# Layer 0's first sweep in an order of its own, with some tile sums on TensorE and the degree scaling on ScalarE

## The chip, the cores and the metric

The kernel runs on one core of a Trainium2 chip. The metric is the device time of one execution in microseconds (us). Before the change three executions took 1262.98, 1265.69 and 1265.24 us, median 1265.24 us.

## What is computed

An input x (4096 x 128) and a dense adjacency matrix adj (4096 x 4096, fp32, 64 MB) go through four graph layers. Each layer adds its output to x, and each takes h = relu(layer_norm(x)) as its input. Cut to what matters:

```python
h = relu(layernorm(x))
rowsum = adj.sum(axis=1)
d = rsqrt(rowsum + 1e-6)
out = (adj * d[:, None] * d[None, :]) @ (h @ W + b)      # layer 0
x = x + relu(batch_norm(out, gamma, beta))
h = relu(layernorm(x)); x1 = silu((adj @ h) @ W1 + b1)   # layer 1
x = x + silu((adj @ x1) @ W1 + b1)
...                                                      # layer 2: weights exp(-(1/adj - 1/mu)^2 / (2 sigma^2)) where adj < 0.5
...                                                      # layer 3: like layer 0, with adj + 1 on the diagonal
```

In layer 0 the row sums of adj must be known before the support rows (h @ W + b) of a panel can be scaled, and so before any product with that panel can begin.

## The kernel before, in words

The adjacency matrix is cut into 64 tiles of 512 x 512 (1 MB each), stored transposed: tile (i, j) holds the 512 rows of panel i against the 512 columns of panel j, as four blocks of 128 partitions. A *product* (i, j) is four fp32 matmuls (L1060): the stationary operand is a 128 x 128 block of the scaled support of panel j, the moving one a 128 x 512 block of the tile, and the sum goes to a PSUM bank of panel i. In the trace each fp32 matmul is two records, so a product is 8 records.

A `Planner` writes out one list of steps; each engine walks this list in order and runs its own part of each step, with semaphore waits written by hand. So the order of the steps is the order of every engine's queue. SyncE (SP) issues the tile loads in this order too, each behind the waits for its slot: there are nine tile slots, and a tenth in layer 0 (the third buffer of `weights`).

Layer 0 has two sweeps over adj. The **first sweep** (`rows` in `sweeps`, L94) visits all 64 tiles, row by row. Each visit is a `row_add` (L872 to L890): VectorE adds the tile to an accumulator of row i (128 x 2048, in `recips`). Behind the eighth tile of the row, two more adds bring the four blocks to one (L888, L889). Tiles at or below the diagonal, and three just above it (`early_layer0`), are also multiplied in this sweep: 39 of the 64 products. They go into `chain` groups. The rest, 25 products, are made in the **second sweep** into `main` groups, with the tiles loaded again.

When row i has been added up, a "degree" panel begins (`STAGES`, L78):
- *fold*: TensorE multiplies the row accumulator by a column of ones (L1100, four matmuls with one column each, 8 records); VectorE copies the sums out of a small PSUM bank and adds 1e-6 (L894, L895); GpSimd takes the power -0.5 (L676), multiplies the support of the panel by it (L682, 128 x 512) and makes a diagonal matrix of it (L687).
- *degree_row*, five ticks later: TensorE multiplies a matrix of ones by this diagonal (L1106), and ScalarE copies it (L743). It scales the rows of the output later on.

The input of a panel has four stages (`STAGES[IN]`): *norm* (statistics on VectorE, L826 to L836; power and shift on GpSimd, L666 and L670, for which two slots exist), *scale* (four ScalarE activations, L753), *transpose* (TensorE L1083, ScalarE's copy L736) and *support* (TensorE L1034 and L1092, ScalarE's copy L740). When panel i starts is set by `SUPPORTS_AT` (L48), in ticks of the sweep. x is loaded in two parts: 0.5 MB ahead of all tiles, 1.5 MB at visit 11 (L631). Products whose tile is in a slot wait in a list `late` and come out when the operand is due or when they have been held for `HOLD` or `LONG_HOLD` visits (`run_due`, L235). The order inside a row is visible in the trace as fold i, one product, then the first product that needs the operand of panel i.

After layer 0's last product (i = 6, j = 7) comes the batch norm, which needs all of the output: nothing of layer 1 starts ahead of it.

The lines that matter here:

```python
48  SUPPORTS_AT = (0, 0, 11, 12, 25, 34, 39, 46)
...
77      IN: [(0, "norm"), (1, "scale"), (3, "transpose"), (4, "support")],
78      "degree": [(0, "fold"), (5, "degree_row")],
...
86  MAKES = {("degree", "fold"): (L0, 3), ...
...
682                      nc.gpsimd.tensor_tensor(operand_of[L0][:, blocks, :], support0[:, blocks, :], d, ALU.mult)\
```

Of the kernel before, what the change touches and what calls it, by code (L numbers as in the profile page):

```python
# [27 lines left out]
P = 128  # L28
# [12 lines left out]
MAIN_BANKS, CHAIN_BANKS, SMALL_BANKS = 3, 2, 3  # L41
IN, L0, L1A, L1B, L2, L3 = "input", 0, 1, 2, 3, 4
# [5 lines left out]
SUPPORTS_AT = (0, 0, 11, 12, 25, 34, 39, 46)  # L48
# [11 lines left out]
HOLD = 7  # L60
LONG_HOLD = 16
X_REST_AT = 11
# [7 lines left out]
def early_layer0(i, j):  # L70
# [6 lines left out]
    IN: [(0, "norm"), (1, "scale"), (3, "transpose"), (4, "support")],  # L77
    "degree": [(0, "fold"), (5, "degree_row")],  # L78
# [7 lines left out]
MAKES = {("degree", "fold"): (L0, 3), ("batch_norm", "scale"): (L1A, 2), (L1A, "dense"): (L1B, 2),  # L86
# [3 lines left out]
def sweeps():  # L90
# [3 lines left out]
    rows = [(i, j, False, j <= i or early_layer0(i, j)) for i in up for j in fresh_last(i, range(NP - 1, i, -1)) + [i]]  # L94
# [13 lines left out]
class Step:  # L108


    def __init__(self, kind, layer=None, i=0, j=0, visit=None, k=None, e=None, bank=None, bank_uses=0, bank_free=None,
                 first=False, last=False, operand=None, products=0, ready=None, stages=None,
                 norm=None, ev=None, ev_free=0, rows=None, rows_free=0, ht=None, ht_free=0, ht_e=None,
                 support=None, diag_free=0, acc_free=0, chain_count=0, main_count=0, n=None):
# [13 lines left out]
        self.diag_free, self.acc_free = diag_free, acc_free  # L128
# [4 lines left out]
class Planner:  # L133
    def __init__(self):
        self.steps, self.visits = [], []
        self.tick = 0
        self.count = dict.fromkeys(["product", "main", "chain", "small", "norm", "first_norms", "result"], 0)
        self.readers = {"ev": [], "rows": [], "ht": []}
        self.open = []
        self.late = []  # L140
        self.made_by, self.due, self.made = {}, {}, {}
        self.silu_norms = []
        self.summing_rows = False
        self.groups, self.bank_user = {}, {}
        self.size = {}
# [18 lines left out]
    def stage(self, panel):  # L164
# [53 lines left out]
        elif what == "fold":  # L218
            self.made["fold", i] = self.small("fold", i=i, support=self.made["support", i],
                                              diag_free=self.made.get(("degree_row", i - 1), -1) + 1).e  # L220
            made_by = ("pool", i)
        elif what == "degree_row":
            panel.e = self.small("degree_row", i=i).e
            self.made["degree_row", i] = panel.e
# [9 lines left out]

    def run_due(self):  # L235
# [6 lines left out]
        kept = [t for t in self.late if t[0] <= len(self.visits) - (LONG_HOLD if t[3] > t[2] and t[1] == L0 else HOLD)]  # L242
# [126 lines left out]
    def tile_loads(self):  # L369

        first, last = {}, {}
        for v in self.visits:
            v.k = v.radial = v.added = 0
        for t, s in enumerate(self.steps):
            uses_tile = s.kind in ("row_add", "radial_seed", "radial_newton", "radial_mask", "add_ones") or s.kind == "product" and s.layer != L2
# [5 lines left out]
            elif s.kind == "row_add":  # L381

                v.added = s.visit + (1 if s.n else 2)
                if s.n == 1:
                    last[s.visit - 1] = t
# [28 lines left out]
    def run(self):  # L414
# [5 lines left out]
        for n, (main, chain, tiles) in enumerate(all_sweeps):  # L420
            if main == L1A:
                self.layer0_visits = len(self.visits)
            if chain == L0:
                for i in range(NP):

                    self.begin(IN, i, SUPPORTS_AT[i])
# [7 lines left out]
            self.summing_rows = chain == L0  # L434
            self.run_due()
            for i, j, m, ch in tiles:
                if (main, i, j) == (L0, 2, NP - 1):

                    self.emit("layer3_degrees", e=self.made["fold", NP - 1])
                v = len(self.visits)  # L440
                self.visits.append(Step("visit", i=i, j=j))
                if chain == L0:
                    self.emit("row_add", visit=v, i=i, n=v % NP, last=v % NP == NP - 1,
                              acc_free=self.made.get(("fold", i - 2), -1) + 1)
                    if j == i:
                        self.begin("degree", i, self.tick)
                if m:
                    self.product(v, main, i, j, "main")
                if ch:
                    if self.due.get((chain, j), 1 << 30) <= self.tick and not self.summing_rows:  # L450
# [3 lines left out]
                if chain == L0:  # L454
                    self.tick += 1
# [9 lines left out]
def graph_layers_kernel(nc, x_in, adj_in, w0, b0, gamma, beta, w1, b1, w2, b2, mu, sigma, w3, b3, out):  # L465
# [5 lines left out]
    with ExitStack() as ctx:  # L471
# [23 lines left out]
        diag = sb("diag", [P, B, P])  # L495
# [22 lines left out]
        ln_var = sb("ln_var", [P, 2, B])  # L518
        ln_negmean = sb("ln_negmean", [P, 2, B])
        ln_rstd = sb("ln_rstd", [P, 2, B])  # L520
        ln_scale = sb("ln_scale", [P, B])
        ln_shift = sb("ln_shift", [P, 2, B])
# [11 lines left out]
        small = [psum(f"small_{b}") for b in range(SMALL_BANKS)]  # L534

# [17 lines left out]
        rows_added = sem("rows_added")  # L553
        blocks_added = sem("blocks_added")
# [71 lines left out]
        def _(sp):  # L626
            sp.dma_start(x[:, 0:2 * B, :], x_in[:, 0:2 * B, :]).then_inc(x_loaded[0], 16)
            for s in steps:
                if s.kind == "load":
                    v = visits[s.visit]  # L630
                    if s.visit == X_REST_AT:  # L631
                        sp.dma_start(x[:, 2 * B:NBLK, :], x_in[:, 2 * B:NBLK, :]).then_inc(x_loaded[1], 16)
                    if v.before is not None:
# [4 lines left out]
                        if old.added:  # L638
                            sp.wait_ge(rows_added, old.added)
                        if old.radial:  # L640
# [10 lines left out]
        def _(pool):  # L651
# [9 lines left out]
            for s in steps:  # L661
                if s.kind == "norm":
                    h = s.norm % 2
# [8 lines left out]
                elif s.kind == "fold":  # L672
                    blocks = slice(B * s.i, B * s.i + B)

                    wait_taken(pool, s.e)
                    nc.gpsimd.tensor_tensor(d0[:, blocks], deg_in[:, blocks], minus_half[:, 0:B], ALU.pow)\  # L676
                        .then_inc(degree_ready, 1)
                    pool.wait_ge(degree_ready, s.i + 1)

                    wait_taken(pool, s.support)  # L680
                    d = d0[:, blocks].unsqueeze(2).broadcast_to([P, B, P])
                    nc.gpsimd.tensor_tensor(operand_of[L0][:, blocks, :], support0[:, blocks, :], d, ALU.mult)\  # L682
                        .then_inc(operand0_ready, 1)
                    if s.i:

                        pool.wait_ge(small_done, s.diag_free)
                    nc.gpsimd.tensor_tensor(diag[:, :, :], ident[:, :].unsqueeze(1).broadcast_to([P, B, P]), d,  # L687
                                            ALU.mult).then_inc(diag_ready, 1)
# [17 lines left out]
        def _(act):  # L706
# [15 lines left out]
            for s in steps:  # L722
# [15 lines left out]
                elif s.kind == "support":  # L738
                    to = support0 if s.layer == IN else operand_of[L2]
                    nc.scalar.activation(to[:, blocks, :], by_block(small[s.bank][:, :]), ACT.Copy)\  # L740
                        .then_inc(small_taken[s.bank], 1)
                elif s.kind == "degree_row":
                    nc.scalar.activation(degree_rows[:, s.i, :], small[s.bank][:, :], ACT.Copy)\  # L743
                        .then_inc(small_taken[s.bank], 1)
                elif s.kind == "scale":

                    h = s.norm % 2
# [61 lines left out]
        def _(dve):  # L809
# [11 lines left out]
            def layer_norm(s, to):  # L821

                h = s.norm % 2
# [7 lines left out]
                if s.layer in (IN, "batch_norm"):  # L831

                    if s.norm >= 2:
                        dve.wait_ge(normed, s.norm - 1)
# [6 lines left out]
                then(nc.vector.tensor_tensor(scratch[:, h, :, :], xs, over_blocks(ln_mv[:, :, 0]), ALU.subtract))  # L841
# [5 lines left out]
                nc.vector.scalar_tensor_tensor(out=to, in0=scratch[:, h, :, :], scalar=0.0, in1=over_blocks(scale),  # L847
# [19 lines left out]
            dve.wait_ge(first_consts_loaded, 32)  # L867
            split_bias(0)
            dve.wait_ge(x_loaded[0], 16)
            for s in steps:  # L870
                blocks = slice(B * s.i, B * s.i + B)
                if s.kind == "row_add":  # L872
# [3 lines left out]
                    if s.n == 1:  # L876

                        if s.i >= 2:
                            dve.wait_ge(small_done, s.acc_free)
                        before = tile_of(s.visit - 1)  # L880
                        nc.vector.tensor_tensor(acc, before, tile, ALU.add).then_inc(rows_added, 2)  # L881
                    elif s.n:
                        dve.wait_ge(rows_added, s.visit)
                        nc.vector.tensor_tensor(acc, acc, tile, ALU.add).then_inc(rows_added, 1)  # L884
                    if s.last:

                        dve.wait_ge(rows_added, s.visit + 1)
# [3 lines left out]
                elif s.kind == "fold":  # L891
                    dve.wait_ge(small_done, s.e + 1)
                    sums = small[s.bank][:, 0:B]
                    nc.vector.tensor_copy(row_sum[:, blocks], sums)  # L894
# [252 lines left out]
```

## Time and profile before

| | |
|---|---|
| runs shown | 1262.98, 1265.24, 1265.69 us |
| span of the profiled execution, first to last instruction | 1260.2 us |
| what the three runs have more than this span | 2.8 to 5.5 us |
| PE (TensorE matmul) busy | 1196.4 us, 95% of the span |
| VectorE (DVE), ScalarE (ACT), GpSimd (POOL) busy | 740.6, 621.1, 145.2 us |
| layer 0's products, first to last | 39.1 to 308.5 us |
| first product of layer 1 | 320.3 us |

The profiler's page gives the span of its execution, 1260.2 us, and no further time for it; the three runs were timed apart. PE is busy nearly all of the time, but the first two of 40 slices of the span (31.5 us each) show 2 and 6 tenths. DMA is at 9 to 10 tenths of its engines in the first slices, at 417 to 425 GB/s from 12 us on.

### The profile page before, as it was taken

Reading aid. Unit: us, or ns where it says so; the run is one execution under the profiler, and the core shown is the slowest. Engines: PE = TensorE matmul, PEld = TensorE weight load, DVE = VectorE, ACT = ScalarE, POOL = GpSimd, SP = SyncE. Lnnn points to the kernel's source line nnn. Section 1 sums busy time; section 2 is a strip of 40 time slices with the busy share of each in tenths; the row PEclk is TensorE's granted clock in tenths of the full one; section 3 lists DMA queues with packets and bytes.
Section 4 is the critical chain, followed back from the end, with each engine's and each line's share of the span. In section 5 each row is a group of like instructions: output and inputs, shape, how many; then the busy total and the mean of one; then the engine's idle time right before and its main releaser. Section 6 shows DMA issues by size and latency. Waiting matters only on the chain.

```text
span 1260.2 us, 8861 instructions
## 1 busy us (share of the span) xinstructions
PE 1196.4 (95%) x3124; PEld 553.0 (44%) x3124; DVE 740.6 (59%) x816; ACT 621.1 (49%) x445; POOL 145.2 (12%) x92
## 2 busy tenths in 40 slices
PE   2689999998899999999999999999999999999998
PEld 1344444444444444444444444444444444444444
DVE  7899665123776666577546467776367666741123
ACT  2112000000888787797755778887427485810000
POOL 2554232010410000000001000000110000000000
PEclk9999999999999999999999999999999999999999
DMA  9998987787388798487788544554765755648871
GB/s 368 422 408 344 350 319 282 287 306 256 102 339 325 300 341 326 179 321 267 275 346 346 202 164 172 195 200 167 277 227 229 300 206 228 217 170 302 307 271 33
DMA packets 50950, 336.38 MB, mean 267 GB/s; under 512 B 5584, under 2 KB 10204, under 8 KB 10332
## 3 DMA queue, kind: packets, MB, share of 16 engines
q1 hardware_dynamic: 41616, 303.06, 64.0%
q10 hardware_dynamic: 9292, 32.78, 6.5%
q8 instruction: 25, 0.41, 0.1%
q14 instruction: 17, 0.14, 0.0%
HBM read 303.31 MB, written 32.51 MB: 266 GB/s over the span
## 4 chain that ended last, share of the span: by engine, by line
PE 86%; DVE 4%; issue 3%; POOL 3%; DMA 2%; ACT 1%; SPq 0%; DVEq 0%; POOLq 0%; ACTq 0%
PE main L1060 52%; PE chain L1060 28%; PE small L1069 2%; DMA tiles<-in_adj_dram 2%; PE small L1092 1%; POOL d L676 1%; DVE recips L884 1%; POOL ln_rstd L666 1%; POOL operand_b L682 1%; DVE weights L1007 1%; PE small L1077 1%; DVE weights L1000 1%; DVE recips L881 1%; PE small L1034 1%; PE small L1100 0%
## 5 line engine op out<-in xcount | busy, mean ns | idle before, releaser
L1060 PE MATMUL main<-tiles,operand_b 128*128 128x512 f32 x792 | 347.4, 592 | 1.1 <-POOL operand_b L682 1.1
L1060 PE MATMUL chain<-tiles,operand_b 128*128 128x512 f32 x688 | 313.8, 602 | 16.6 <-POOL operand_b L682 16.6
L1060 PE MATMUL main<-tiles,operand_a 128*128 128x512 f32 x512 | 227.0, 596 | 3.5 <-issue 3.5
L1060 PEld LDWEIGHTS main<-tiles,operand_b 128*128 128x128 f32 x792 | 148.4, 190 | 178.4 <-issue 178.4
L1060 PEld LDWEIGHTS chain<-tiles,operand_b 128*128 128x128 f32 x688 | 131.7, 193 | 182.1 <-issue 182.1
L1000 DVE TENSOR_TENSOR weights<-tiles,recips 128x2048 f32<-128x2048 f32 x64 | 147.1, 2298 | 108.9 <-ACT recips L790 82.6
L1007 DVE SCALAR_TENSOR_TENSOR weights<-tiles,recips 128x2048 f32<-128x2048 f32 x64 | 148.1, 2314 | 81.9 <-ACT recips L799 81.9
L798 ACT ACTIVATE recips<-recips,radial 128x2048 f32<-128x2048 f32 x64 | 127.9, 1999 | 76.7 <-DVE recips L1002 72.2
L1060 PEld LDWEIGHTS main<-tiles,operand_a 128*128 128x128 f32 x512 | 96.9, 191 | 121.1 <-issue 121.1
L1002 DVE SCALAR_TENSOR_TENSOR recips<-weights,recips 128x2048 f32<-128x2048 f32 x64 | 146.7, 2292 | 2.2
L789 ACT ACTIVATE recips<-tiles,tiny 128x2048 f32<-128x2048 f32 x64 | 127.6, 1993 | 32.2 <-DVE weights L1007 31.4
L799 ACT ACTIVATE recips<-recips,radial 128x2048 f32<-128x2048 f32 x64 | 128.2, 2003 | 2.1
L1060 PE MATMUL main<-weights,operand_a 128*128 128x512 f32 x288 | 128.4, 592 | 0.7 <-issue 0.7
L790 ACT ACTIVATE recips<-recips 128x2048 f32<-128x2048 f32 x64 | 122.3, 1911 | 2.0
L884 DVE TENSOR_TENSOR recips<-recips,tiles 128x2048 f32<-128x2048 f32 x44 | 104.7, 2380 | 4.8 <-DMA tiles<-in_adj_dram 1.1
L731 ACT ACTIVATE partial<-chain 128x512 f32<-128x512 f32 x28 | 16.5, 589 | 176.3 <-PE chain L1060 176.1
L666 POOL TENSOR_TENSOR ln_rstd<-ln_var,minus_half 128x4 f32<-128x4 f32 x32 | 56.0, 1751 | 393.0 <-DVE ln_var L839 355.8
L1060 PE MATMUL chain<-weights,operand_a 128*128 128x512 f32 x224 | 100.4, 592 | 0.0
L1060 PEld LDWEIGHTS main<-weights,operand_a 128*128 128x128 f32 x288 | 54.1, 190 | 65.9 <-issue 65.9
L1060 PEld LDWEIGHTS chain<-weights,operand_a 128*128 128x128 f32 x224 | 42.2, 190 | 51.7 <-issue 51.4
L947 DVE TENSOR_TENSOR sums_t<-main,partial 128x512 f32<-128x512 f32 x21 | 14.5, 689 | 85.0 <-PE main L1060 85.0
L701 POOL TENSOR_SCALAR_AFFINE_SELECT weights<-weights 128x2048 f32<-128x2048 f32 x8 | 15.4, 1920 | 381.4 <-DVE weights L1007 381.4
(99 smaller groups left out, 582.1 us busy)
## 6 DMA issues: line engine op xcount, KB each, us to landing
tiles<-in_adj_dram SPq DMA_DIRECT2D x249, 1024.0 KB, 5.2
kept_weights<-weights ACTq DMA_DIRECT2D x29, 1024.0 KB, 7.5
weights<-kept_weights SPq DMA_DIRECT2D x29, 1024.0 KB, 4.8
weights<-in_adj_dram SPq DMA_DIRECT2D x9, 1024.0 KB, 5.8
out_dram<-scratch ACTq DMA_DIRECT2D x8, 256.0 KB, 2.3
x<-in_x_dram SPq DMA_DIRECT2D x1, 1536.0 KB, 23.5
x<-in_x_dram SPq DMA_DIRECT2D x1, 512.0 KB, 5.0
w_sb<-in_L_gnn_W_dram ACTq DMA_DIRECT2D x3, 64.0 KB
```

What stands on the lines that cost most here:

```text
L666: nc.gpsimd.tensor_tensor(ln_rstd[:, h, :], ln_var[:, h, :], minus_half[:, 0:B], ALU.pow)\
L731: nc.scalar.activation(partial[:, s.i, :], banks[s.bank][:, :], ACT.Copy)\
L789: then(nc.scalar.activation(y, tile_of(s.visit), ACT.Ln, bias=tiny[:, 0:1]))
L790: nc.scalar.activation(y, y, ACT.Exp, scale=-1.0).then_inc(recip_seeded, 1)
L798: then(nc.scalar.activation(y, y, ACT.Square, bias=radial[:, 2:3]))
L799: nc.scalar.activation(y, y, ACT.Exp, scale=radial[:, 4:5]).then_inc(exp_done, 1)
L884: nc.vector.tensor_tensor(acc, acc, tile, ALU.add).then_inc(rows_added, 1)
L1000: then(nc.vector.tensor_tensor(t, tile_of(s.visit), y, ALU.mult))
L1002: nc.vector.scalar_tensor_tensor(out=flat(y), in0=flat(t), scalar=2.0, in1=flat(y), op0=ALU.subtract, op1=ALU.mult).then_inc(recip_done, 1)
L1007: nc.vector.scalar_tensor_tensor(out=weights[:, s.n % S_SLOTS, :, :], in0=tile_of(s.visit), scalar=CUTOFF, in1=recips[:, s.m % Y_SLOTS, :, ...
L1060: last = nc.tensor.matmul(bank[:, :], operand_of[s.layer][:, B * s.j + b, :], moving[:, b, :], start=s.first and b == 0, stop=s.last and b ...
L1069: last = nc.tensor.matmul(small[s.bank][:, b * P:b * P + P], sums_t[:, s.ev % 2, b * P:b * P + P], w_sb[:, 3 if s.layer == L3 else 1, :], ...
```

## The change

The first sweep gets a function of its own, `first_sweep`, which writes out the order of the steps. In it:
- **x and norms first.** SP issues both parts of x ahead of all tiles. The statistics of all eight panels come on VectorE ahead of its first row add (`LN_SLOTS` = 8 slots for them), the splitting of the bias behind the first two. Scales, transposes and supports are then placed by hand: in row 0 the transposes 0 to 3 and the supports 0 to 2, in row 1 the transposes 4 to 7 and the supports 3 to 7.
- **Raw folds.** The tiles at positions 0, 1, 6 and 7 of row 0 and at position 7 of rows 1 and 2 aren't added by VectorE. TensorE sums each with 16 matmuls of one column, with a 128 x 128 block of the tile as the stationary operand, straight into a PSUM bank (`ROW_SUMS_BANK`) where the folds of all rows add up too.
- **Degrees through ScalarE.** ScalarE reads the sums out of PSUM (two activations of 128 x 4), GpSimd takes the power alone, ScalarE scales the support (four activations of 128 x 128, one semaphore step each, so that the first matmul waits for one block) and makes the diagonal (four more). The diagonal has two buffers, in `silu`.
- **Order of products.** Row 0: none. Row 1: product (0,0) behind the second tile's add, (1,0) behind the fourth. From row 2 on: (i,0), (i-1,i-1), in rows 2 to 4 (i-2,i-1), then (i,1) and so on, with degree_row i-1 as the fourth item, spread over the eight visits. Fold i is emitted in the last visit of row i; in rows 1 to 5 one product, (i+1,0), lies between it and the first product that needs the operand of panel i.
- Row 1 visits tile (1,0) first. Degree row 7 and product (7,7) come behind main product (0,4) of the second sweep.

```diff
+ROW_SUMS_BANK = ("main", 1)
-SUPPORTS_AT = (0, 0, 11, 12, 25, 34, 39, 46)
+LAST_ROW_AFTER = (L0, 0, 4)
+RAW_FOLDS = {0: (0, 1, 6, 7), 1: (7,), 2: (7,)}
+FIRST_ROWS = (" ".join(f"norm {i}" for i in range(8)),
+              "scale 0 scale 1 transpose 0", "transpose 1 scale 2 support 0", "transpose 2 scale 3 support 1",
+              "transpose 3 scale 4 support 2", "", "", "")
+SECOND_ROWS = ("transpose 4 scale 5 support 3", "product 0 0", "transpose 5 scale 6 support 4 transpose 6 scale 7",
+               "product 1 0", "support 5 transpose 7 support 6", "support 7", "degree_row 0", "")
+LN_SLOTS = 8
...
+    def first_sweep(self, rows):
...
+                todo = [f"product {i} 0", f"product {i - 1} {i - 1}"]
+                todo += [f"product {i - 2} {i - 1}"] if early_layer0(i - 2, i - 1) else []
+                todo += [f"product {i} {j}" for j in range(1, i)]
+                todo.insert(3, f"degree_row {i - 1}")
+                orders, given = [], 0
+                for n in range(NP):
+                    upto = -(-(n + 1) * len(todo) // NP) if n < NP - 1 else len(todo)
+                    upto = upto if n >= NP - 2 else min(upto, len(todo) - 1)
+                    orders.append(" ".join(todo[given:upto]))
+                    given = upto
...
+                if n in raw:
+                    folds_of_row.append(self.emit("raw_fold", visit=v, i=i, n=folds))
...
+                if n == NP - 1:
+                    folds_of_row.append(self.emit("fold", i=i, n=folds))
...
+                    self.emit("degrees", i=i, n=folds_of_row[-1].n, support=self.made["support", i],
+                              diag_free=self.made.get(("degree_row", i - 2), -1) + 1)
+                    self.made_by[L0, i] = ("scaled", i)
+                run(orders[n])
...
             sp.dma_start(x[:, 0:2 * B, :], x_in[:, 0:2 * B, :]).then_inc(x_loaded[0], 16)
+            sp.dma_start(x[:, 2 * B:NBLK, :], x_in[:, 2 * B:NBLK, :]).then_inc(x_loaded[1], 16)
...
-                    if s.visit == X_REST_AT:
-                        sp.dma_start(x[:, 2 * B:NBLK, :], x_in[:, 2 * B:NBLK, :]).then_inc(x_loaded[1], 16)
...
-                    nc.gpsimd.tensor_tensor(operand_of[L0][:, blocks, :], support0[:, blocks, :], d, ALU.mult)\
-                        .then_inc(operand0_ready, 1)
...
+                elif s.kind == "degrees":
+                    act.wait_ge(folds_done, s.n + 1)
+                    nc.scalar.activation(deg_in[:, blocks], row_sums[:, blocks], ACT.Copy, bias=DEG_EPS)
+                    nc.scalar.activation(row_sum[:, blocks], row_sums[:, blocks], ACT.Copy).then_inc(sums_read, 1)
+                    wait_taken(act, s.support)
+                    act.wait_ge(degree_ready, s.i + 1)
+                    for n in range(B * s.i, B * s.i + B):
+                        nc.scalar.activation(operand_of[L0][:, n, :], support0[:, n, :], ACT.Copy, scale=d0[:, n:n + 1])\
+                            .then_inc(operand0_ready, 1)
...
+                    for b in range(B):
+                        last = nc.scalar.activation(diag[:, s.i % 2, b, :], ident[:, :], ACT.Copy,
+                                                    scale=d0[:, B * s.i + b:B * s.i + b + 1])
+                    last.then_inc(diag_ready, 1)
...
+                elif s.kind == "raw_fold":
+                    wait_loaded(pe, s.visit)
+                    for b in range(B):
+                        for k in range(B):
+                            last = nc.tensor.matmul(row_sums[:, B * s.i + b:B * s.i + b + 1],
+                                                    tile_of(s.visit)[:, k, b * P:b * P + P], ones[:, 0:1],
+                                                    start=s.first and b == k == 0, stop=s.last and b == k == B - 1)
+                    last.then_inc(folds_done, 1)
```

## Rows read from the trace of the kernel before

**Rows 1.** The page: busy time and share of PE, weight loads, and the others.
```profile
PE 1196.4 (95%) x3124; PEld 553.0 (44%) x3124; DVE 740.6 (59%) x816; ACT 621.1 (49%) x445; POOL 145.2 (12%) x92
```

**Rows 2.** Busy time by stretch: PE, PEld, DVE, ACT, POOL, then clock, DMA share, GB/s.
```profile
0.00:20.00 20.00, 2.72 (x10) 1.58 (x10) 12.83 (x33) 5.54 (x11) 6.82 (x14) 1.00 0.90 338
20.00:40.00 20.00, 7.26 (x27) 5.89 (x27) 16.89 (x19) 1.31 (x3) 6.34 (x3) 1.00 1.01 422
...
120.00:140.00 20.00, 17.59 (x50) 8.25 (x49) 15.62 (x10) 1.55 (x3) 8.42 (x3) 0.91 0.84 336
```

**Rows 3.** Waits of PE, 0 to 310 us: us in total, times, longest.
```profile
PE small L1083 <- ACT rows L753: 19.6, 3, 15.0
PE chain L1060 <- POOL operand_b L682: 16.6, 6, 5.9
...
PE small L1092 <- ACT rows_t L736: 3.2, 4, 2.0
PE main L1060 <- POOL operand_b L682: 1.1, 1, 1.1
```

**Rows 4.** Instructions in order of time, 0 to 45 us: start, us, engine, line.
```profile
8.68 0.85 DVE L826 BATCH_NORM_STATS2 ln_stats<-x 128x6 f32<-128x128 f32 x4
...
10.51 1.03 POOL L666 TENSOR_TENSOR ln_rstd<-ln_var,minus_half 128x4 f32<-128x4 f32 x1 [8.81 <-DVE ln_var L836]
...
11.89 2.29 DVE L881 TENSOR_TENSOR recips<-tiles 128x2048 f32<-128x2048 f32 x1
...
12.03 3.02 POOL L666 TENSOR_TENSOR ln_rstd<-ln_var,minus_half 128x4 f32<-128x4 f32 x1 [0.21 <-DVE ln_var L836]
13.19 1.65 ACT L753 ACTIVATE rows<-x,ln_shift,ln_rstd 128x128 f32<-128x128 f32 x4
...
19.52 0.60 ACT L736 ACTIVATE rows_t<-small 128x512 f32<-128x512 f32 x1 [0.72 <-PE small L1083]
22.49 1.78 PEld L1092 LDWEIGHTS small<-w_sb,rows_t 128*128 128x128 f32 x8 [0.44 <-issue]
...
26.97 2.29 DVE L884 TENSOR_TENSOR recips<-recips,tiles 128x2048 f32<-128x2048 f32 x1 [0.19 <-DMA tiles<-in_adj_dram]
...
31.39 1.84 PE L1100 MATMUL small<-ones,recips 128*128 128x1 f32 x8 [6.83 <-DVE recips L889]
...
39.14 5.97 PE L1060 MATMUL chain<-tiles,operand_b 128*128 128x512 f32 x8 [5.91 <-POOL operand_b L682]
```

**Rows 5.** PE alone in order of time, 95 to 309 us.
```profile
95.11 0.60 PE L1083 MATMUL small<-ident,rows 128*128 128x128 f32 x4
...
96.45 1.16 PE L1092 MATMUL small<-w_sb,rows_t 128*128 128x128 f32 x8 [0.42 <-ACT rows_t L736]
97.44 3.60 PE L1060 MATMUL chain<-tiles,operand_b 128*128 128x512 f32 x8
...
128.69 0.95 PE L1100 MATMUL small<-ones,recips 128*128 128x1 f32 x8
...
129.50 3.68 PE L1060 MATMUL chain<-tiles,operand_b 128*128 128x512 f32 x8
135.59 8.80 PE L1060 MATMUL chain<-tiles,operand_b 128*128 128x512 f32 x16 [2.41 <-POOL operand_b L682]
...
287.79 20.76 PE L1060 MATMUL main<-tiles,operand_b 128*128 128x512 f32 x48
308.49 0.48 PE L1111 MATMUL small<-biases,ones 1*128 1x128 f32 x2
```

**Rows 6.** One line's instructions, L676 (GpSimd's power for the degrees): min/median/max ns.
```profile
L676 POOL TENSOR_TENSOR d<-deg_in,minus_half x8: 1007/3026/3029, 33.6 to 218.7; 128x4 f32<-128x4 f32 x8
```

**Rows 7.** Around one degree chain, 129 to 134 us: VectorE and GpSimd.
```profile
129.86 2.29 DVE L881 TENSOR_TENSOR recips<-tiles 128x2048 f32<-128x2048 f32 x1
129.99 3.03 POOL L676 TENSOR_TENSOR d<-deg_in,minus_half 128x4 f32<-128x4 f32 x1 [15.72 <-DVE deg_in L895]
...
133.09 2.35 POOL L682 TENSOR_TENSOR operand_b<-operand_a,d 128x512 f32<-128x512 f32 x1
```

More of the change, by code:

```diff
@@ L76 @@
 STAGES = {
-    IN: [(0, "norm"), (1, "scale"), (3, "transpose"), (4, "support")],
-    "degree": [(0, "fold"), (5, "degree_row")],
+    IN: [(0, "norm"), (0, "scale"), (0, "transpose"), (0, "support")],
     "batch_norm": [(0, "bn_apply"), (2, "untranspose"), (2, "norm"), (3, "scale")],
@@ L84 @@
 }
-MAKES = {("degree", "fold"): (L0, 3), ("batch_norm", "scale"): (L1A, 2), (L1A, "dense"): (L1B, 2),
+MAKES = {("batch_norm", "scale"): (L1A, 2), (L1A, "dense"): (L1B, 2),
          (L1B, "support"): (L2, 2), (L2, "norm"): (L3, 1)}
@@ L217, in stage @@
                 self.made["support", i] = s.e
[L218 to L224, printed above, removed]
         if (layer, what) in MAKES:
@@ L233, in begin, with run @@
         return panel
+    def first_sweep(self, rows):
+        inputs = [Step("panel", layer=IN, i=i, stages=list(STAGES[IN])) for i in range(NP)]
+        visit_of = {}
+        def run(orders):
+            words = orders.split()
+            while words:
+                what, i = words.pop(0), int(words.pop(0))
+                if what == "product":
+                    j = int(words.pop(0))
+                    self.product(visit_of[i, j], L0, i, j, "chain")
+                elif what == "degree_row":
+                    self.made["degree_row", i] = self.small("degree_row", i=i).e
+                else:
+                    assert inputs[i].stages[0][1] == what, (what, i)
+                    self.stage(inputs[i])
+        folds = 0
+        for i in range(NP):
+            if i < 2:
+                orders = (FIRST_ROWS, SECOND_ROWS)[i]
+            else:
+                todo = [f"product {i} 0", f"product {i - 1} {i - 1}"]
[8 more added lines that the diff above has]
+                    given = upto
+            raw, adds = RAW_FOLDS.get(i, ()), 0
+            folds_of_row = []
+            for n, (_, j, _, _) in enumerate(rows[NP * i:NP * i + NP]):
+                v = len(self.visits)
+                self.visits.append(Step("visit", i=i, j=j))
+                visit_of[i, j] = v
+                if n in raw:
+                    folds_of_row.append(self.emit("raw_fold", visit=v, i=i, n=folds))
+                    folds += 1
+                else:
+                    s = self.emit("row_add", visit=v, i=i, n=adds, last=adds == NP - len(raw) - 1)
+                    s.before, s.free_fold = self.row_visit if adds else None, self.made.get(("fold", i - 2), -1) + 1
+                    self.row_visit = v
+                    adds += 1
+                    self.row_adds += adds > 1
+                    s.adds = self.row_adds
+                if n == NP - 1:
+                    folds_of_row.append(self.emit("fold", i=i, n=folds))
+                    self.made["fold", i] = folds
+                    folds += 1
+                    folds_of_row[0].first, folds_of_row[-1].last = True, True
+                    self.emit("degrees", i=i, n=folds_of_row[-1].n, support=self.made["support", i],
+                              diag_free=self.made.get(("degree_row", i - 2), -1) + 1)
+                    self.made_by[L0, i] = ("scaled", i)
+                run(orders[n])
+        self.last_row = visit_of[NP - 1, NP - 1]
@@ L423, in run @@
             if chain == L0:
-                for i in range(NP):
-                    self.begin(IN, i, SUPPORTS_AT[i])
+                self.first_sweep(tiles)
+                continue
             if main == L1A:
@@ L1054, in _ @@
                     group, evacuations = s.bank_free
+                    if s.first and s.bank == ROW_SUMS_BANK:
+                        pe.wait_ge(sums_read, NP)
                     if s.first and evacuations:
```

116 lines of the change are left out of this document (53 added, 63 removed).

## The prediction

> **What bounds the kernel now.** The page comes first: PE is busy for 1196 of 1260 us [rows 1]. Where PE has a queue of ready work, a microsecond is won only by removing PE's work or its idle time. The stretches of 20 us say where that idle time lies: 2.7 and 7.3 us busy in the first two, and after that small holes [rows 2]. In these stretches DMA moves 422 GB/s at a share of 1.01 of its engines, so row 0 arrives as fast as it can. The list of PE's waits over layer 0 then names the releasers [rows 3]: GpSimd's scaled support, 17.7 us in seven waits, of which 5.9 us are the one ahead of the first product, so 11.8 us in six later ones; ScalarE's scaled rows, 19.6 us, of which 15.0 are the start and 2.3 lie between the first two transposes of the kernel, so 2.3 us after the first product; ScalarE's transposed rows, 3.2 us. Last, the order in time. The first product starts at 39.14 us [rows 4]. From there to 308.5 us PE goes through 64 products and the small work, and the batch norm behind them needs all of it [rows 5]. So what the change gives is how much earlier that last product ends; everything behind it keeps its order and moves as a block.
>
> Two levels of PE's clock are in the rows. Warm, a product starts 3.43 us after the one before (six from 287.79 to about 308.4) [rows 5]; the first one, at 1.2 GHz for most of its length, shows 5.97 us [rows 4]. The weight loads of a support stand 1.78/8 = 0.22 us apart at 22.49 us, and the first fold takes 1.84 us for its 8 records [rows 4]; the same fold at 128.69 us is followed by a product 0.81 us later [rows 5]. So early small work runs at the 1.2 GHz level, although the clock column of the stretches shows 1.00 there [rows 2], and I go by the durations.
>
> **Term 1, the start of the products.** The second part of x, three quarters of 2 MB or 1.57 million bytes, at 422 GB/s [rows 2], now stands ahead of the tiles: 3.7 us. The add that waited for the eighth tile of row 0 started at 26.97 us [rows 4], so this tile now lands at 30.7, the seventh 2.5 us earlier, the first at about 13.1. VectorE: two norms take 11.89 - 8.68 = 3.2 us, so eight take 12.8; with the bias split they end at about 21, and the three adds (2.3 each) and the two short ones at 30. That hides behind the tiles. GpSimd's power takes 1.03 us beside the statistics but 3.02 beside a row add [rows 4]; the norms are now ahead of all adds, so eight take about 10 us, hidden.
> PE has four raw sums of 32 records. At the folds' rates one costs 4 x 0.81 = 3.3 us warm and 4 x 1.84 = 7.1 us cold (its first record hidden). Whether streams of weight loads with one column each raise the clock, no row shows. I take that they do after some 5 us: raw sum one runs from 13.1 to 19.2, two to 22.5. Then transposes 0 to 3 and supports 0 to 2 alternate with ScalarE (copy 0.6, scale 1.65 [rows 4], transpose 0.5): some 2.9 us a round, to 31.0. Raw sums three and four end at 37.6, the fold at 38.4. The bounds: 35.5 if PE did not wait for ScalarE, 53.9 if all of it is cold. Then the degree chain: two tiny ScalarE activations, GpSimd's power, one 128 x 128 activation. Tiny activations aren't in the trace: VectorE's like ones are 0.15, a 128 x 128 one 0.4 (1.65/4); I take 0.3. The power is 1.0 to 3.0 [rows 6]. It was 3.0 in the median because VectorE started an add 0.13 us ahead of it, and it ended 0.8 us behind that add [rows 7]; now the two engines are out of step, so I take the middle, 2.0. With the semaphores: 3.2 us (2.3 to 4.7). The first product starts at 41.6: **+2.5 us**. The fold of row 0 waits for PE now, not for VectorE.
> The Trainium skill (SBUF — State Buffer, Terms) says that VectorE and GpSimd take the shared port pair exclusively, for a full instruction. The trace agrees, 3.02 against 1.03 us [rows 4]; by that rule each power could wait out one add at most if it gets the port in the next gap, which gives the 3.0 again.
>
> **Term 2, the first product's cold part.** It lost about 2 us at 39.14; with PE nearly busy ahead of it I take half: **-1.0** (bounds 0 and -2).
>
> **Term 3, the degree gaps.** Before, the operand came 135.59 - 129.50 = 6.1 us behind the fold, with 3.4 covered by a product: 2.41 idle [rows 5]; in all 11.8. ScalarE now scales a first block of 128 in 0.4 instead of GpSimd's 2.35 [rows 7], and VectorE does not stop for the fold. A chain of 2.3 to 4.7 behind a cover of 3.43 leaves 0 to 1.3, I take 0.3 for each of six: 1.8. **-10.0** (bounds -11.8 and -4.0). ScalarE stays about 3.5 us longer for the operand and the diagonal; queued behind it are the evacuation of a chain bank and, in row 1, copies and scales (term 5).
>
> **Term 4, the clock behind the gaps.** The product pair at 135.59 shows 8.80 us where a warm one takes 3.43 + 3.60 = 7.03, 1.77 more, and the stretch has a mean clock of 0.91 [rows 2, 5]; it happened twice in these gaps: -3.5. The raw sums of rows 1 and 2 may look like idleness and bring one back: **-1.8** net (bounds -3.5 and +3.5).
>
> **Term 5, supports.** A panel's transpose and support take 97.44 - 95.11 less 0.42 idle = 1.9 us [rows 5]. Before, six panels came behind the first product, 11.4 us; now three transposes and four supports (transpose 4 and support 3 fill the first degree chain), 7.1: **-4.3**. Their waits were 2.3 + 3.2 = 5.5 us [rows 3]. In row 1 the scales 5 and 6 now stand behind ScalarE's degree step, and PE is to wait about 1.8 and 1.2 us for them, and some tenths: 3.5. **-2.0**.
>
> **Term 6, raw sums of rows 1 and 2.** New work on PE, warm: 2 x 3.3 = **+6.6** (7.1 each if cold). Folds, degree rows and products keep their number. Product (7,7) and degree row 7 go into the second sweep, where PE has other work on both sides: 0.
>
> **The sum**: 2.5 - 1.0 - 10.0 - 1.8 - 4.3 - 2.0 + 6.6 = **-10.0 us**; span 1250, layer 0's last product ending at about 298.5. The median run lies 5.0 us above the span shown, so 1255. That PE, not DMA, ends each row: row 3's last tile lands at 13.1 - 2.5 + 32 x 2.49 = 90 us, and with the adds its fold could run at 95, while PE reaches it near 101; later rows give PE 20 us of products and more for 20 us of tiles.
>
> **Rivals.**
> *A, the raw sums stay at the low clock (slower).* For: two supports nearly back to back left PE at the low level: the second, at 22.49 us, still has its loads 0.22 apart, as the fold at 31.39 has [rows 4]; a raw sum has one column where those have 128. Against: a raw sum has no hole at all, and weights go into the array all through it. Place: PE in row 0. The raw sums end at 20.2 and 27.3, transposes and supports at 37.8, the other two at 52.0, the fold at 53.9, the chain at 57.1. The start is then 18.0 later instead of 2.5, term 2 is 0, and term 4 loses 1.7: -10.0 + 15.5 + 1.0 + 1.7 = +8.2, 1273 us. It decides once over 10 us of the four sums' 28 are not won back, that is where the clock rises only behind the second of them.
> The Trainium skill (TensorE: Matmul & The Clock Gate, "What's actually happening") has the clock released by sustained activity of PE; by that rule the sum is mine if loading weights is activity, and A's if not.
> *B, the degree chain hardly shortens.* VectorE's adds now come without a pause, and each power takes its full 3.0 [rows 6]: gaps of 1.1 instead of 0.3, and the first start 1 us later: -10.0 + 4.8 + 1 = -4.2, 1261 us.
> *C, the order gives nothing.* PE starves for tiles, because slots come free later (raw tiles, and tiles held for products): what is saved behind gaps is waited for at L1060 from DMA. Against: 417 to 422 GB/s is needed only in the first rows. About 1265 us.
>
> **Chances.** Forecast 0.58, A 0.20, B 0.15, C 0.07. My own case spans 1249 to 1260 from the bounds of terms 1 to 4. The range takes in B and C and the nearer part of A: 1247 to 1271. A measurement of this kernel can tell 0.2% (2.5 us) from no change. Faster by more: nearly all of the forecast and of B, 0.72; within it 0.08; slower 0.20.
>
> **What would show it.** Right: the first product near 41.6 us, weight loads of raw sums 0.1 us apart from the second on, holes of at most 1 us ahead of the first product with a new operand in rows 2 to 6, powers between 1.0 and 3.0, the last product of layer 0 ending near 298. Wrong: loads 0.22 apart in all four raw sums and a start near 57 (A); gaps of 1 us and more with powers all at 3.0 (B); PE waiting at L1060 for DMA (C). The distance from layer 0's last product to the end of the span should stay at 952 us; if it does not, the cause is outside the first sweep.

## The result, and the profile after

Four runs with the change took 1258.36, 1258.39, 1259.89 and 1260.73 us, median 1259.14, against 1265.21 before: ratio 0.996, 95% interval 0.9947 to 0.9974. That is 6.1 us (0.4%) faster; 10 were forecast. The time lies in the range, but the way to it is not the forecast's: the start of the products came 9 us later than I had it, and other terms paid for that.

PE in order of time, to be read against [rows 4, 5]. L1171 is a raw sum (32 records a tile), L1162 the fold, L1122 a product, L1145 and L1154 transpose and support.

```profile
12.60 13.79 PE L1171 MATMUL main<-ones,tiles 128*128 128x1 f32 x64 [12.60 <-DMA tiles<-in_adj_dram]
26.25 1.95 PE L1145 MATMUL small<-ident,rows 128*128 128x128 f32 x8
...
34.78 1.16 PE L1154 MATMUL small<-w_sb,rows_t 128*128 128x128 f32 x8
35.78 10.13 PE L1171 MATMUL main<-ones,tiles 128*128 128x1 f32 x64
45.77 1.85 PE L1162 MATMUL main<-ones,recips 128*128 128x1 f32 x8
...
50.90 4.80 PE L1122 MATMUL chain<-tiles,operand_b 128*128 128x512 f32 x8
55.53 0.60 PE L1145 MATMUL small<-ident,rows 128*128 128x128 f32 x4
...
58.91 3.60 PE L1122 MATMUL chain<-tiles,operand_b 128*128 128x512 f32 x8
62.44 0.39 PE L1090 MATMUL small<-bias_parts,bf_ones 3*128 3x512 bf16 x1
...
67.00 1.02 PE L1178 MATMUL small<-silu,ones 128*128 128x512 f32 x2
67.86 4.53 PE L1171 MATMUL main<-ones,tiles 128*128 128x1 f32 x32
72.25 1.85 PE L1162 MATMUL main<-ones,recips 128*128 128x1 f32 x8
73.96 5.28 PE L1122 MATMUL main<-weights,operand_b 128*128 128x512 f32 x8
79.08 7.03 PE L1122 MATMUL chain<-tiles,operand_b 128*128 128x512 f32 x16
...
90.24 3.63 PE L1171 MATMUL main<-ones,tiles 128*128 128x1 f32 x32
93.73 1.37 PE L1162 MATMUL main<-ones,recips 128*128 128x1 f32 x8
94.95 6.72 PE L1122 MATMUL chain<-weights,operand_b 128*128 128x512 f32 x8
101.51 3.60 PE L1122 MATMUL main<-tiles,operand_b 128*128 128x512 f32 x8
...
306.92 0.48 PE L1183 MATMUL small<-biases,ones 1*128 1x128 f32 x2
```

The first two raw sums take 13.8 us, 0.21 us a record: by these durations the 1.2 GHz level to the end, though the clock column of that stretch shows 1.00, as it does for the early work before the change. Small matmuls of 128 columns then bring the clock up (the support at 34.78 takes 1.16 us, as a warm one). The third raw sum starts warm, but in the course of these two the clock falls: 10.1 us for both, and the fold behind them takes 1.85 us like the cold one before the change [rows 4]. The same happens in rows 1 and 2, where the product behind the fold pays as well (5.1 and 6.6 us from start to start instead of 3.43).

The stretches of the same kernel (columns as in [rows 2]: PE, PEld, DVE, ACT, POOL, clock, DMA share, GB/s):

```profile
12.60:26.20 13.60, 13.60 (x64) 13.60 (x65) 12.81 (x58) 0.88 (x3) 10.52 (x12) 1.00 1.02 419
...
35.70:45.80 10.10, 10.10 (x68) 10.10 (x66) 8.36 (x4) 1.48 (x4) 0.00 (x0) 0.70 1.01 418
45.80:53.30 7.50, 7.50 (x25) 5.35 (x26) 7.04 (x5) 3.57 (x13) 1.91 (x1) 0.50 0.81 336
67.80:74.00 6.20, 6.20 (x42) 6.14 (x40) 4.74 (x3) 0.60 (x1) 0.00 (x0) 0.71 1.02 431
90.20:94.30 4.10, 4.10 (x38) 4.06 (x37) 3.77 (x3) 0.00 (x0) 0.00 (x0) 1.00 1.02 432
94.30:101.10 6.80, 6.80 (x13) 3.19 (x13) 6.41 (x3) 2.69 (x10) 1.69 (x1) 0.50 0.72 302
```

PE is busy without a hole in the last five, and the granted clock is 1.00 in one of them and 0.70, 0.50, 0.71 and 0.50 in the others. So here the busy share of PE doesn't tell whether its clock holds. PE's waits of 0 to 310 us are down to two groups:

```profile
PE main L1171 <- DMA tiles<-in_adj_dram: 12.6, 1, 12.6
PE small L1145 <- ACT rows L818: 1.2, 2, 0.9
```

Against [rows 3]: no wait at all for a scaled operand. The power on GpSimd, L735 (min/median/max ns), against [rows 6]:

```profile
L735 POOL TENSOR_TENSOR d<-deg_in,minus_half x8: 1006/1984/3131, 48.0 to 213.7; 128x4 f32<-128x4 f32 x8
```

### The profile page after: what moved, and what is told of

Read it like the earlier page. It is cut to its first block, busy times and chain, and to the rows that moved or that the text cites. A ratio compares the mean times of both kernels' runs of the same rounds, so it can differ in the third digit from the quotient of the medians.

```text
span 1259.0 us, 9271 instructions
## 1 busy us (share of the span) xinstructions
PE 1228.9 (98%) x3316; PEld 588.2 (47%) x3316; DVE 717.8 (57%) x794; ACT 641.9 (51%) x525; POOL 90.9 (7%) x76
## 4 chain that ended last, share of the span: by engine, by line
PE 94%; DVE 2%; ACT 1%; DMA 1%; issue 1%; SPq 0%; POOL 0%; DVEq 0%; ACTq 0%
PE main L1122 54%; PE chain L1122 32%; PE main L1171 3%; PE small L1131 2%; PE small L1154 1%; DMA tiles<-in_adj_dram 1%; PE small L1145 1%; PE small L1090 1%; PE main L1162 1%; DVE weights L1065 1%; PE small L1139 1%; DVE weights L1058 1%; PE small L1178 1%; DVE recips L1060 0%; ACT recips L854 0%
## 5 line engine op out<-in xcount | busy, mean ns | idle before, releaser
L1122 PE MATMUL main<-tiles,operand_b 128*128 128x512 f32 x784 | 343.5, 592 | 0.0
L1122 PE MATMUL chain<-tiles,operand_b 128*128 128x512 f32 x688 | 308.1, 594 | 0.0
L1122 PE MATMUL main<-tiles,operand_a 128*128 128x512 f32 x512 | 227.5, 597 | 3.5 <-issue 3.5
L1122 PEld LDWEIGHTS main<-tiles,operand_b 128*128 128x128 f32 x784 | 147.2, 190 | 176.8 <-issue 176.8
L1122 PEld LDWEIGHTS chain<-tiles,operand_b 128*128 128x128 f32 x688 | 130.7, 191 | 162.0 <-issue 160.4
L1122 PEld LDWEIGHTS main<-tiles,operand_a 128*128 128x128 f32 x512 | 97.1, 192 | 121.4 <-issue 121.4
L1122 PE MATMUL main<-weights,operand_a 128*128 128x512 f32 x288 | 128.4, 592 | 0.7 <-issue 0.7
L1122 PE MATMUL chain<-weights,operand_a 128*128 128x512 f32 x224 | 100.4, 592 | 0.0
L946 DVE TENSOR_TENSOR recips<-recips,tiles 128x2048 f32<-128x2048 f32 x39 | 89.4, 2292 | 11.3 <-DMA tiles<-in_adj_dram 10.2
L1122 PEld LDWEIGHTS main<-weights,operand_a 128*128 128x128 f32 x288 | 54.1, 190 | 66.0 <-issue 65.9
L725 POOL TENSOR_TENSOR ln_rstd<-ln_var,minus_half 128x4 f32<-128x4 f32 x32 | 46.1, 1441 | 389.3 <-DVE ln_var L904 355.8
L1122 PEld LDWEIGHTS chain<-weights,operand_a 128*128 128x128 f32 x224 | 42.3, 190 | 51.7 <-issue 51.4
L825 ACT ACTIVATE sums_t<-partial,bn_affine 128x512 f32<-128x512 f32 x8 | 6.3, 804 | 81.4 <-DVE bn_affine L986 79.0
```

Of the source, the lines that this page charges most:

```text
L725: nc.gpsimd.tensor_tensor(ln_rstd[:, h, :], ln_var[:, h, :], minus_half[:, 0:B], ALU.pow)\
L1122: last = nc.tensor.matmul(bank[:, :], operand_of[s.layer][:, B * s.j + b, :], moving[:, b, :], start=s.first and b == 0, stop=s.last and b ...
```

## The experiments

All but the last, a second profile of the kernel before, start from the changed kernel. Each ratio is against the kernel before on the same chip, with its 95% interval. Theory T came from the profile after: raw sums cost PE time at the low level, and pull the clock down for what follows. Rival R: the order of the small steps and ScalarE's copies set the start.

**No raw sums.**

```diff
-RAW_FOLDS = {0: (0, 1, 6, 7), 1: (7,), 2: (7,)}
+RAW_FOLDS = {}
```

> No raw sums at all; VectorE adds all eight tiles of every row. Theory T (raw sums cost PE time at the 1.2 GHz level and also pull the clock down for what follows): VectorE finishes row 0 near 21.1 + 7 x 2.3 + 1.9 = 39 us, the first product starts near 44 instead of 50.9 (-7), and rows 1 and 2 lose two raw sums (6.9 us) and the low clock around them (7.1 us): about 1259 - 21 = 1238 us. Rival R (the late start comes from the order of transposes, supports and ScalarE's copies, and the low clock from waits of PE): the start stays near 50 and only the 6.9 us of raw sums go: about 1252 us.

Median 1248.61 us, ratio 0.9868 (0.9841 to 0.9894): about 10 us better than the change, half of what T had. The start is at 51.63 us, not 44. In VectorE's order of time the reason stands in its first row; the changed kernel's first row stands ahead of it:

```profile
5.76 0.87 DVE L891 BATCH_NORM_STATS2 ln_stats<-x 128x6 f32<-128x128 f32 x4 [5.76 <-DMA x<-in_x_dram]
...
12.45 0.87 DVE L891 BATCH_NORM_STATS2 ln_stats<-x 128x6 f32<-128x128 f32 x4 [12.45 <-DMA tiles<-in_adj_dram]
...
44.47 1.22 DVE L950 TENSOR_TENSOR recips<-recips 128x1024 f32<-128x1024 f32 x1
```

The norms are ordered behind visit 0. With that visit a raw fold, VectorE has nothing to wait for; as a row add it waits for the tile before it may begin the norms, 12.45 instead of 5.76 us. So raw sum 0 does a second thing, which I had not seen: it lets the norms start. PE's fold then waits 17.4 us for VectorE. What T says of rows 1 and 2 holds: from 60 to 290 us the stretch shows a clock of 1.00 and PE busy for 228.9 of 230 us.

**Raw sums only where VectorE is busy with norms.**

```diff
+RAW_FOLDS = {0: (0, 1)}
```

> Raw sums only for the first two tiles of row 0, while VectorE makes the norms. T: VectorE adds tiles up to the last one, which lands near 30.7, and is done near 35; the fold follows the supports at 36 at the high level, the first product starts near 40 (-11), and rows 1 and 2 are as in the run without raw sums (-14): about 1234 us. R: start near 50, about 1252 us.

Median 1243.19, ratio 0.9826 (0.9801 to 0.9851). The first product starts at 39.75 us, as T had it; R would have it near 50 and is out. The total is 9 us short of T, because now PE is early enough to starve in row 2:

```profile
35.55 0.95 PE L1162 MATMUL main<-ones,recips 128*128 128x1 f32 x8
...
39.75 3.67 PE L1122 MATMUL chain<-tiles,operand_b 128*128 128x512 f32 x8 [1.10 <-ACT operand_b L798]
...
69.75 3.70 PE L1122 MATMUL main<-tiles,operand_b 128*128 128x512 f32 x8 [1.37 <-DMA tiles<-in_adj_dram]
76.55 1.87 PE L1162 MATMUL main<-ones,recips 128*128 128x1 f32 x8 [3.10 <-DVE recips L951]
78.28 5.84 PE L1122 MATMUL chain<-weights,operand_b 128*128 128x512 f32 x8
```

VectorE itself waited for a tile there. Behind the wait of 3.1 us the clock is low: 1.87 us for the fold and 5.7 for the product. (The wide version with the same raw sums, below, has the same 3.1 us and no low clock behind it.)

**Raw sums in row 0 only.**

```diff
+RAW_FOLDS = {0: (0, 1, 6, 7)}
```

> Raw sums in row 0 as in the change, none in rows 1 and 2. T: the start stays at 50.9, no low clock after the first product but for its own start; 6.9 + 7.1 us less: about 1245 us. R: the low clock in rows 1 and 2 comes from elsewhere and stays, 6.9 us less: about 1252 us.

Median 1249.07, ratio 0.9873 (0.985 to 0.9896), between T's 1245 us and R's 1252. So the trace has to decide:

```profile
52.16 4.77 PE L1122 MATMUL chain<-tiles,operand_b 128*128 128x512 f32 x8
...
294.90 0.48 PE L1183 MATMUL small<-biases,ones 1*128 1x128 f32 x2
```

The first product starts at 52.16 us and layer 0's last one ends 12.0 us ahead of the change's (294.90 against 306.92), 13.3 counted from the start. From 60 to 290 us the clock is 1.00, where the change had 0.97, and no wait for a scaled operand has come back. So the low clock of rows 1 and 2 came with their raw sums, as T has it, and the two cost near 13 us, of which 6.9 is their own warm time.

**The same weight loads, 128 columns instead of one.** The weight loads are the same; each sum is made 128 times over. Two things come along that the lines below don't show: the folds multiply by 128 columns too, and PE waits ahead of a row's first sum until ScalarE has read the row before. In the run without raw sums and in the one with raw sums in row 0 only the folds had one column each (8 records), and the clock was still 1.00 from 60 to 290 us, so the folds alone don't explain what follows.

```diff
-        row_sums = banks[ROW_SUMS_BANK][:, 0:NBLK]
+        row_sums = banks[ROW_SUMS_BANK][:, :]
...
-                            last = nc.tensor.matmul(row_sums[:, B * s.i + b:B * s.i + b + 1],
-                                                    tile_of(s.visit)[:, k, b * P:b * P + P], ones[:, 0:1],
+                            last = nc.tensor.matmul(row_sums[:, b * P:b * P + P],
+                                                    tile_of(s.visit)[:, k, b * P:b * P + P], ones[:, :],
```

> The change as it is, but every raw sum and fold multiplies by 128 columns of ones instead of one (the bank then holds 128 equal columns per block, and ScalarE reads one of each). The weight loads are the same. T with the clause that columns streamed, not weights loaded, hold the clock up: raw sums at the 2.4 GHz level after the first few us, records 0.11 apart, the first product near 42 (-9), no low clock in rows 1 and 2 (-7): about 1243 us. If weight loads and columns count alike, or if the low level has another cause: no change, about 1259 us with loads still 0.21 apart in the first two raw sums.

Median 1244.83, ratio 0.984 (0.9817 to 0.9863): 14 us better than the change for doing more. PE in order of time (L1175 is the raw sum):

```profile
12.74 8.88 PE L1175 MATMUL main<-ones,tiles 128*128 128x128 f32 x64 [12.74 <-DMA tiles<-in_adj_dram]
...
29.66 7.31 PE L1175 MATMUL main<-ones,tiles 128*128 128x128 f32 x64
...
40.22 3.67 PE L1122 MATMUL chain<-tiles,operand_b 128*128 128x512 f32 x8 [0.51 <-ACT operand_b L798]
...
56.63 3.73 PE L1175 MATMUL main<-ones,tiles 128*128 128x128 f32 x32
60.20 1.06 PE L1164 MATMUL main<-ones,recips 128*128 128x128 f32 x8
61.09 3.60 PE L1122 MATMUL main<-weights,operand_b 128*128 128x512 f32 x8
```

8.9 us for the first two raw sums instead of 13.8, 7.3 instead of 10.1 for the next two, and no low clock behind any of them (it is 1.00 from 60 to 290 us); the first product at 40.22. The number of weight loads and the busy share are the same in both kernels, and once the clock is high so is the pace: 3.57 us from start to start for a raw sum of 128 columns, 3.49 for one of a single column. What differs is the columns streamed: in the run with 128 of them the clock came up and held, in the one with a single column it did not.

**GpSimd scales the support again.**

```diff
-                    for n in range(B * s.i, B * s.i + B):
-                        nc.scalar.activation(operand_of[L0][:, n, :], support0[:, n, :], ACT.Copy, scale=d0[:, n:n + 1])\
-                            .then_inc(operand0_ready, 1)
...
+                    nc.gpsimd.tensor_tensor(operand_of[L0][:, blocks, :], support0[:, blocks, :], d, ALU.mult)\
+                        .then_inc(operand0_ready, 1)
```

> The change, but GpSimd multiplies the support by the power again in one instruction of 128 x 512 (as before the change); ScalarE keeps the sums and the diagonal. If ScalarE's scaling is what closed the waits ahead of the first product with a new operand: a chain of about 0.4 + 2 to 3 + 1 to 2.4 = 4 to 6 us behind a product of 3.43, so waits of 1 to 2.4 us in rows 2 to 6 and sometimes a low clock behind them, 1266 to 1273 us. If the order of products or the free-running VectorE closed them: within 2 us of the change, 1259.

Median 1268.23, ratio 1.0022 (1.0008 to 1.0035), where the change has 0.996: all of its gain is gone. PE's waits (0 to 290 us) come back, though not as many as before the change:

```profile
PE chain L1123 <- POOL operand_b L740: 4.9, 4, 2.3
```
```profile
53.20 5.14 PE L1123 MATMUL chain<-tiles,operand_b 128*128 128x512 f32 x8 [1.37 <-POOL operand_b L740]
...
170.26 7.10 PE L1123 MATMUL chain<-tiles,operand_b 128*128 128x512 f32 x16 [2.30 <-POOL operand_b L740]
...
317.24 1.94 PE L1140 MATMUL small<-ident,sums_t 128*128 128x128 f32 x8 [4.52 <-ACT sums_t L826]
```

In the profiled execution the first transpose of the batch norm starts at 317.24 instead of 312.04 us: 5.2 us, by size about these waits. The ratios lie 0.6% apart, 8 us; its ten runs spread from 1265.36 to 1271.16, so what the rest is one profile doesn't show. The median is in the expected range, though only two waits of over 1 us came back behind the start. Of the 4.9 us, 1.37 lie ahead of the first product, so 3.5 are to be set against the 11.8 us of gaps before the change: under a third of the closed gaps is shown to be ScalarE's scaling. In rows 1 and 2 no wait came back, but there the product behind the fold is itself slow (5.3 and 5.1 us) and covers more of the chain. The rest comes with the other parts (VectorE not stopping for the fold, two products behind fold 6), which were not tried apart.

**Wide sums, fewer of them.** Two versions that join what had paid, with raw sums for tiles 0, 1, 6, 7 of row 0, and for tiles 0 and 1 only.

> 128 columns of ones as in the run before (1244.8 us), and raw sums only in row 0 (tiles 0, 1, 6, 7). Two raw sums of 3.5 us each go from rows 1 and 2. If PE is the bound there: 1238 us. If tiles are (the run with raw sums only for tiles 0 and 1 waited 1.4 us for DMA and 3.1 us for VectorE in row 2): the 7 us become such waits for the most part, 1241 to 1244 us.

> 128 columns of ones, raw sums only for tiles 0 and 1 of row 0. The start: VectorE done near 35, PE idle from 30 on and so perhaps at the low level at the fold: first product between 38.5 and 41, against 40.2. Rows 1 and 2 as in the run with raw sums in row 0 alone. 1237 to 1243 us.

Medians 1241.50 (ratio 0.9815, 0.9796 to 0.9834) and 1241.28 (0.9818, 0.9798 to 0.9838): the same, and the lowest of all, 1.8% under the kernel before, though their intervals overlap with that of the run with one column and raw sums 0 and 1 (0.9826). PE's waits in the second one say what limits it now:

```profile
PE main L1164 <- DVE recips L951: 9.5, 3, 5.8
```

5.8 us of it is the fold of row 0, where VectorE adds from 21.5 to 35.3 us without a pause; 3.1 is row 2, where the last tile lands too late for VectorE. For the version with four raw sums (2.1 us of waits for VectorE, 1.6 of it in row 2) the second outcome of the expectation came in, 1241 to 1244 us: tiles and their adds bound row 2, and about half of the 7 us of raw sums was lost again.

**The kernel before, profiled again.**

> The kernel before, profiled once more. The profile the forecast was made from had a span of 1260.2 us, below the median of its runs less what lies around the span. If what differs from run to run is how often a wait of 2.4 us for GpSimd's operand brings the low clock: the same waits at the same places within 0.3 us, but another number of low stretches, and layer 0's last product ending 0 to 5 us from 308.5. If the waits themselves differ (DMA): other waits.

The span was 1264.9 us. Its waits for the scaled operand are the same, 16.6 and 1.1 us. But now three of them are followed by a low stretch, where two were, and layer 0's last product ends at 312.75 us instead of 308.49:

```profile
65.27 8.80 PE L1060 MATMUL chain<-tiles,operand_b 128*128 128x512 f32 x16 [2.40 <-POOL operand_b L682]
...
139.85 8.80 PE L1060 MATMUL chain<-tiles,operand_b 128*128 128x512 f32 x16 [2.41 <-POOL operand_b L682]
166.55 7.11 PE L1060 MATMUL chain<-tiles,operand_b 128*128 128x512 f32 x16 [2.41 <-POOL operand_b L682]
194.98 8.80 PE L1060 MATMUL chain<-tiles,operand_b 128*128 128x512 f32 x16 [2.40 <-POOL operand_b L682]
```

That third stretch is 1.7 of the 4.3 us. The other 2.6 are there before the fold of row 1 (58.38 instead of 55.73 us): a wait for ScalarE's copy is 2.81 instead of 1.97 us, and the work behind it runs low. The first profile and then the second:

```profile
48.70 1.16 PE L1092 MATMUL small<-w_sb,rows_t 128*128 128x128 f32 x8 [1.97 <-ACT rows_t L736]
...
48.77 1.90 PE L1092 MATMUL small<-w_sb,rows_t 128*128 128x128 f32 x8 [2.81 <-ACT rows_t L736]
```

So the expectation held for the waits for the scaled operand, while this wait for ScalarE differs by more than the 0.3 us it allowed. A wait of 2.41 us costs 1.7 us more in some places and nothing in others. In [rows 5] the one at 135.59 pays; here the pair behind the wait at 166.55 takes 7.11 us and pays nothing.

## Why the prediction missed

The sign and the likeliest place of the gain, the closed degree gaps, were right. The step that failed is in **term 1**: "I take that they do after some 5 us", that is, that the raw sums raise the clock. They do not, and they bring a high clock down. The four took 23.9 us, where they would take 13.2 at the high level throughout: over 10 us not won back, which was rival A's own mark. So A's mechanism, at 0.20, is the one that came in at the start. Its time, 1273 us, did not: it kept the clock low through the transposes and supports, and so had 14.2 us instead of 10.1 for the third and fourth sum, the first product at 57 instead of 50.9; and it took over terms 3 and 5, which brought more than forecast.

Term by term, forecast and profile after:
- *Start of the products*: +2.5; 50.90 - 39.14 = +11.8. Raw sums at 13.8 and 10.1 us in place of 9.4 and 6.6 in my sum, and the fold and the steps behind it cold. The landing of the tiles (first raw sum at 12.60 against 13.1), the norms' cover and the power's 1.9 us were as worked out; the degree chain, 47.6 to 50.4, took 2.8 against 3.2, with tiny activations of 0.17, and PE's own cold transpose and support (47.47 to 50.90) ended behind it.
- *First product*: -1.0; the next step begins 4.6 us behind it instead of 5.8: -1.2.
- *Degree gaps*: -10.0; all 11.8 us are gone. In the run with raw sums in row 0 only the products behind the folds of rows 1 and 2 are warm, and no such wait is there either. The run with GpSimd's scaling gives ScalarE's a part of it, 3.5 us; the power's median fell from 3.0 to 2.0 us, the middle that I took. The Trainium skill (SBUF — State Buffer, Terms) has VectorE and GpSimd take a shared port pair exclusively, for a full instruction. The trace agrees: the longest power, 3.13 us, began 0.03 us behind the start of an add of 2.29 us and ended 0.87 us behind that add.
- *Clock behind the gaps*: -1.8; 67.86 to 79.08 and 90.24 to 101.51 us each hold 7.7 us of warm work in 11.2, +7.1, and 3.5 are gone from the gaps: +3.6, at the upper bound of +3.5.
- *Supports*: -4.3 and -2.0; transposes 5 to 7 and supports 4 to 7 with their waits take 67.00 - 55.53 less the product's 3.5 = 7.9 us, against 16.9: -9.0. The waits behind ScalarE's degree step were 0.9 us, not 3.5. The slow first product hides little of that: in the run with raw sums 0 and 1 only, where it is warm, the wait behind it is 0.39 us and the other again 0.91.
- *Raw sums of rows 1 and 2, own time*: +6.6; 32 warm records of 0.107 us are 3.4 each, +6.9.

The sum of these is +0.3; layer 0's last product ended at 306.9 instead of 308.5, 1.6 us earlier, so 1.9 us more went than the terms hold, and these were not followed one by one. Behind it nothing moved: 1259.0 - 306.9 = 952 us, as forecast.

So the two profiled executions differ by 1.2 us and the medians by 6.1. Both profiles were off the middle of their kernels, to opposite sides. The profile before had a span of 1260.2 us, where the median span of twenty other executions is 1262.75; the profile after had 1259.0, the longest of its four, whose median is 1257.45. That is 1.2 + 2.55 + 1.55 = 5.3 us. The other 0.8 lies outside the span: there the kernel before spends 2.0 to 3.0 us in twenty-one other executions, the changed one 1.7 to 1.8 in its four; why, no run shows. The forecast's -10 was made from the profile before, and in the profile after the mechanism gave only -1.2. That the median came within about 4 us of 1255 is thus partly luck. The second profile of the kernel before shows what an execution can lose beyond the one I read: a low stretch behind one wait more, and one behind a longer wait near the start. That the removal of such waits is what the median gained is argued from these traces, not shown. To name what lies between a span and a run, 5.0 us, a constant mixed 2.8 us outside the span with an execution that was quicker than most.

Rival B (the chain hardly shortens) and rival C (waits for tiles) did not occur in the change: PE waited for no scaled operand, and for no tile behind 12.6 us. C is what the better versions meet next, in row 2.

The Trainium skill (TensorE: Matmul & The Clock Gate, "What's actually happening") has sustained activity release the clock. With 128 columns the trace agrees; with one column, 13.8 us of back-to-back weight loads and matmuls did not release it.

## What to carry to other kernels

In this kernel a matmul with one column took as long as one with 128 (0.109 against 0.112 us a record at the high clock), and 32 or 64 such records in a row left a low clock to what came right behind them. A sum over partitions on TensorE was better off streaming 128 columns, 127 of them useless, and in rows 1 and 2 it was better left on VectorE (1241.5 against 1244.8 us). A short wait of PE cost more than its length in some executions and not in others, so read what a wait costs from more than one profile before you put a price on it. And where work moves ahead of the first wait of an engine, look what that wait stands in front of: here the norms hung on whether visit 0 was a raw sum.

## What was not expected of the hardware

- 64 records of one column, back to back: 13.79 us, the low level throughout. 64 records of 128 columns, also from the low level: 8.88 us.
- One column from a high clock: the granted clock fell to 0.5 while PE was 100% busy. Eight such records alone, the folds, left it at 1.00.
- The same kernel, the same four waits of 2.4 us: two low stretches behind them in one profile, three in the next, at 1.7 us each; the spans lay 4.7 us apart, 2.6 of it from another low stretch.
- A ScalarE activation of 128 x 4 out of PSUM showed 0.17 us, near VectorE's 0.15 for a like one.
